# Early fusion kernel: image rows in 128-row blocks, edge filters of the first two images as band matmuls, and a rebuilt first-batch chain

## The diff under test

- Row r of an image lies in partition r mod 128, block r div 128. Loads and stores then move one row (1 KB) at a time, where a pair of rows (2 KB) lay together before. `gray` has three planes (up, here, down), and a shift of rows has six DMAs instead of four.
- The filters of images 0 and 1: for each filter and dx one band matrix (three diagonals), made by one ScalarE and two VectorE operations, and one matmul for each block; a fourth matmul with three rows adds the row across the seam of the two blocks, which a DMA brings.
- The first-batch chain has another order on every engine: loads, constants, folds, mix, blend, norm tiles shared by VectorE and ScalarE, w0 and w2, and the tokens and statistics of image 1 behind x2_low(0).
- In every batch: `hT` is made in one operation, `mid` is made from PSUM with folded constants, the sign of s0 is put on x2 and not on w0, and the mixer output reads its weights from zT without a stride.

```diff
-                sp.dma_start(img[:, par], x[n].rearrange("c (p j) w -> p c j w", j=2)).then_inc(ld_img[par].sem, 16)
+                sp.dma_start(img[:, par], x[n].rearrange("c (j p) w -> p c j w", p=P)).then_inc(ld_img[par].sem, 16)
...
+            def load_seam(n):
+
+                wait(sp, gray_sum, n, 2)
+                for slot, row in ((0, gray[0:1, n, 1, 1, 0:D]), (1, gray[P - 1:P, n, 1, 0, 0:D])):
+                    three = bass.AP(row.tensor, row.offset, [list(row.ap[0]), [1, 3], [1, D]])
+                    sp.dma_start(seam[:, n, slot], three).then_inc(seam_rows[n], 16)
...
+            for c in range(3):
+                sp.dma_start(img[:, 0, c], x[0, c].rearrange("(j p) w -> p j w", p=P)).then_inc(ld_colour[c], 16)
             sp.sem_inc(st_out.sem, st_out.start)
-            sp.dma_start(rows_all[:], row_pack.partition_broadcast(P)).then_inc(ld_row, 16)
-            for c in range(3):
-                sp.dma_start(img[:, 0, c], x[0, c].rearrange("(p j) w -> p j w", j=2)).then_inc(ld_colour[c], 16)
-            sp.dma_start(cols[:], col_pack).then_inc(ld_col, 16)
-            sp.wait_ge(cleared, 1)
+            load_image(1, 1)
+            sp.wait_ge(h0_clear, 1)
             load_text(0)
-            load_image(1, 1)
+            load_seam(0)
             sp.dma_start(w_in[:], w_pack.rearrange("(f p) n -> p f n", p=P)).then_inc(ld_win, 16)
+            sp.dma_start(k1_raw[:], k1.rearrange("(f p) n -> p f n", p=P)).then_inc(ld_k[1], 16)
+            load_seam(1)
+            sp.wait_ge(gray_clear, 4)
+            sp.dma_start(k0_raw[:], k0.rearrange("(f p) n -> p f n", p=P)).then_inc(ld_k[0], 16)
...
# ScalarE, before the loop
+            band_middle(0, 0)
+            gray_first(0, 0)
+            band_middle(0, 1)
+            band_middle(0, 2)
+            for dx in range(3):
+                band_middle(1, dx)
...
+            gray_first(1, 1)
+            edge_fold_first(0, 0)
+            edge_fold_first(0, 1)
+            act.wait_ge(aff_set, 2)
             act.wait_ge(ld_k[1], 16)
             w1_convert(0, 2)
+            normalize_text_first()
...
+            to_feature_major(0, 0, done=NF)
...
+            middle_tap(0, 0)
+            act.wait_ge(first_hT, 1)
+            middle_tap(0, 1)
+            edge_fold_first(1, 0)
             gate_state(0)
             gate_u(0)
-            gate_g(0, Q[0])
+            gate_g(0)
             w1_convert(2, NH)
+            normalize2_text_first()
+            edge_fold_first(1, 1)
+            act.wait_ge(sgn_set, 2)
             x2_high(0)
             normalize(1, 1)
...
# VectorE, before the loop, from the tokens of image 0 on
+            norm1_stats_first(0, 2)
+            for j in range(2):
+                tokens_first(0, j)
+                dve.wait_ge(first_tok, j + 1)
+                norm1_stats_first(0, j)
             moments_first(0, ln1, st1, mom1)
             norm1_variances(0, 1)
-            tap_matrices(1, 1)
             norm1_bias(0, 0)
             normalize_first(0)
             residual_bias(0, 0)
+            second_half_feature_major()
+            mix_before(0, 0, first=True)
+            mix_after(0, 0)
+            mix_before(0, 1, first=True)
+            mix_after(0, 1)
             norm1_residual(0)
-            dve.wait_ge(ld_col, 16)
-            middle_tap_first(0)
-            mix_before(0, 0)
-            middle_tap_first(1)
-            mix_after(0, 0)
-            mix_before(0, 1)
-            mix_after(0, 1)
+            scan_states(0)
             dve.wait_ge(ld_k[0], 16)
-            V.tensor_tensor(w0[:], k0_raw[:, 0:NF], k0_raw[:, NF:2 * NF], ALU.subtract).then_inc(w0_part, 1)
-            scan_states(0)
-            tokens_done(1)
-            dve.wait_ge(w0_part, 1)
-            V.tensor_scalar(w0[:], w0[:], sgn[:, 0:1], None, ALU.mult).then_inc(w_ready[0], 1)
-            blend(0, Q[1])
-            norm1_stats(1)
-            residual(0, 0)
+            w0_half(0)
+            blend_first()
+            dve.wait_ge(h1_clear, 1)
+            residual(0, 0, out_psum=A)
             norm2_stats(0, 0)
             moments_first(0, ln2, st2, mom2)
             norm2_variance(0, 1)
-            moments_first(1, ln1, st1, mom1)
-            norm1_variances(1, 1)
+            w0_half(1)
             norm2_bias(0)
             normalize2_first()
             x2_low(0)
+            for j in range(2):
+                tokens_first(1, j)
+            norm1_stats_first(1, 2)
+            for j in range(2):
+                norm1_stats_first(1, j)
+            moments_first(1, ln1, st1, mom1)
+            norm1_variances(1, 1)
             norm1_bias(1, 1)
             residual_bias(1, 1)
-            dve.wait_ge(ld_k[2], 16)
-            V.tensor_scalar(w2[:], k2_raw[:], 2.0, -1.0, ALU.mult, ALU.add).then_inc(w_ready[2], 1)
             norm1_residual(1)
...
# TensorE
+            def conv_rows(n, c, j, dx):
+                mm(Q[j][:, c, 0:D], band[:, c, dx], gray[:, n, 1, j, dx:dx + D], start=(dx == 0), stop=False)
+
+            def conv_seam(n, c, j):
+                mm(Q[j][:, c, 0:D], seam_w[:, c, j], seam[:, n, j], start=False, stop=True).then_inc(first_conv, 1)
...
-                        lhs = zT[:, k, t:H:2] if t < 2 else zT[:, k, H:S]
+                        lhs = zT[:, k, t * P:t * P + rows]
...
-            keep_busy(11)
+            keep_busy(13)
             wait(pe, gray_sum, 0, 2)
-            mm(Q[0][:, 1, 0:D], identw[:, 0:P], gray[:, 0, 2, 1:D + 1], start=True, stop=True)
-            mm(Q[0][:, 1, D:2 * D], identw[:, 2:P + 2], gray[:, 0, 1, 1:D + 1], start=True, stop=True).then_inc(first_rows, 1)
-            pe.wait_ge(tap_diag0, 6)
-            pe.wait_ge(tap_mats[0], 6)
-            conv_first(0, 0)
+            for dx in range(3):
+                pe.wait_ge(band_set, dx + 1)
+                for j in range(2):
+                    conv_rows(0, 0, j, dx)
+            pe.wait_ge(seam_w_set, 2)
+            pe.wait_ge(seam_rows[0], 32)
+            for j in range(2):
+                conv_seam(0, 0, j)
+            pe.wait_ge(band_set, 6)
+            for j in range(2):
+                for dx in range(3):
+                    conv_rows(0, 1, j, dx)
+                conv_seam(0, 1, j)
             wait(pe, gray_sum, 1, 2)
-            conv_first(1, 0)
-            pe.wait_ge(tap_diag1, 9)
-            pe.wait_ge(tap_mats[1], 3)
-            conv_first(1, 1, (0,))
-            transposes(norm, norm_ok, 0, pe_t1)
-            pe.wait_ge(tap_mats[1], 6)
-            conv_first(1, 1, (1,))
+            pe.wait_ge(first_abs, 2)
+            for dx in range(3):
+                for j in range(2):
+                    conv_rows(1, 0, j, dx)
+            transposes_first(norm, first_norm, norm_ok, pe_t1)
...
             state_inputs(0)
             u_inputs(0)
+            g_inputs(0, (0,))
             pe.wait_ge(ld_wout, 48)
-            wait(pe, edge_abs_ok, 1, 2)
-            g_inputs(0, Q[0], (0,))
-            state_output(0, Q[1])
-            g_inputs(0, Q[0], (1,))
-            mixer_output(0)
-            keep_busy(15)
-            transposes(norm2, norm2_ok, 0, pe_t2)
+            state_output(0)
+            g_inputs(0, (1,))
+            mixer_output(0, blended=(4, 6), dst=A)
+            for dx in range(3):
+                conv_rows(1, 1, 1, dx)
+            conv_seam(1, 1, 1)
+            keep_busy(8)
+            transposes_first(norm2, first_norm2, norm2_ok, pe_t2)
```

More of the change, by code:

```diff
@@ L128, in early_fusion_kernel @@
         gray_b = sb("gray_b", [P, 2, D])
-        gray = sb("gray", [P, 2, 4, D + 2])
+        gray = sb("gray", [P, 2, 3, 2, D + 2])
         edge = [sb(f"edge{c}", [P, 2, D]) for c in range(2)]
@@ L199, in early_fusion_kernel @@
         ld_k = [sem(f"ld_k{i}") for i in range(3)]
-        cleared = sem("cleared")
+        h0_clear = sem("h0_clear")
         ident_set = sem("ident_set")
[L202 to L211, removed]
-        first_conv = sem("first_conv")
+        gray_clear = sem("gray_clear")
+        hT_clear = sem("hT_clear")
+        h1_clear = sem("h1_clear")
+        pow_const = sem("pow_const")
+        seam_clear = sem("seam_clear")
+        seam_w_set = sem("seam_w_set")
+        seam_rows = [sem(f"seam_rows{n}") for n in range(2)]
+        taps_set = sem("taps_set")
+        band_mid = sem("band_mid")
+        band_up = sem("band_up")
+        band_set = sem("band_set")
+        sgn_set = sem("sgn_set")
+        aff_set = sem("aff_set")
+        mag_set = sem("mag_set")
+        s_set = sem("s_set")
+        mid_const = sem("mid_const")
+        first_conv = sem("first_conv")
+        first_abs = sem("first_abs")
+        first_tok = sem("first_tok")
+        first_norm = sem("first_norm")
+        first_hT = sem("first_hT")
+        first_norm2 = sem("first_norm2")
         w_ready = [sem(f"w_ready{i}") for i in range(3)]
@@ L219, in early_fusion_kernel @@
         ld_txt = sig("ld_txt", 1, 16)
```

(172 more changed lines are left out.)

168 lines of the change are left out of this document (92 added, 76 removed).

## What the kernel has to compute

```python
gray  = einsum('bchw,c->bhw', x, (0.2989, 0.587, 0.114))
edges = conv2d(gray, [sx, sx.T], padding='SAME')        # two 3x3 Scharr filters
h = concat([abs(edges).sum(1) / 2, txt], axis=1)        # (8, 333, 256)
# mixer on xn = layernorm(h):
m = depthwise_conv3(layernorm(xn) * ln_g + ln_b) + mix_b   # over the tokens
u, xs = tanh(m @ Wi + bi), tanh(m @ Wsin + bsin)
decay, select = sigmoid(m @ Wd + bd), sigmoid(m @ Wsel + bsel)
states = scan(decay * state + (1 - decay) * xs)
y = select * states @ Wso + bso;  g = sigmoid(m @ Wg + bg)
h = h + xn + (g * y + (1 - g) * u) @ Wout + bout
# binary network on layernorm(h): weights are +1 or -1
h0 = 2 * relu(s0 * concat([x2, -x2]) @ (2 k0 - 1))      # 512 -> 1024
h1 = 2 * relu(s1 * h0 @ (2 k1 - 1))                     # 1024 -> 1024
out = h + s2 * h1 @ (2 k2 - 1)                          # 1024 -> 256
```

## Baseline

| | |
|---|---|
| time, median of 3 | 355.82 us |
| profiled execution, span | 353.6 us |
| PE busy | 344.6 us (97%) |
| DVE busy | 274.1 us (78%) |
| ACT busy | 163.0 us (46%) |
| POOL busy | 24.1 us (7%) |
| PE in the chain of waits that ended last | 88% |
| granted PE clock | at least 0.9 in all slices |

### Its profile

How to read it: one execution, slowest core, us unless ns; L and a number is a source line. 1 busy time by engine, 2 the same in 40 slices (tenths; PEclk the granted TensorE clock), 3 DMA queues, 4 the chain that set the end, 5 groups by cost and what they waited for, 6 DMA issues and landing times.

```text
span 353.6 us, 6180 instructions
## 1 busy us (share of the span) xinstructions
PE 344.6 (97%) x2244; PEld 244.2 (69%) x2244; DVE 274.1 (78%) x596; ACT 163.0 (46%) x296; POOL 24.1 (7%) x35
## 2 busy tenths in 40 slices
PE   6999899999999999999999999999999999999996
PEld 5874766678666876678666876678666876678665
DVE  3999799986999779986999779986999773445212
ACT  4566895207732485207732485207732465033110
POOL 4020200020000200020000200020000200000000
PEclk9999999999999999999999999999999999999999
DMA  7911013001300013001300012001100010001001
GB/s 209 321 26 75 0 26 104 2 1 49 105 16 1 0 62 104 0 0 48 105 14 0 0 62 104 0 0 48 29 0 0 2 39 3 0 0 40 2 0 39
DMA packets 11303, 14.45 MB, mean 41 GB/s; under 512 B 2132, under 2 KB 6936, under 8 KB 11288
## 3 DMA queue, kind: packets, MB, share of 16 engines
q1 hardware_dynamic: 11288, 14.25, 12.7%
HBM read 9.96 MB, written 2.73 MB: 36 GB/s over the span
## 4 chain that ended last, share of the span: by engine, by line
PE 88%; DVE 6%; DMA 2%; POOL 1%; issue 1%; ACT 1%; DVEq 0%; POOLq 0%; SPq 0%
PE psQ L967 25%; PE psQ L968 24%; PE psQ L1011 12%; PE psB L960 6%; PE psA L918 5%; PE psB L918 4%; PE psB L926 3%; PE psA L892 3%; DMA img<-in_x_dram 2%; PE psB L930 2%; PE psA L951 2%; PE psB L968 1%; PE psB L967 1%; DVE edge L579 1%; POOL gray L343 0%
## 5 line engine op out<-in xcount | busy, mean ns | idle before, releaser
L967 PE MATMUL psQ<-r0h,w 128*128 128x333 f16 x512 | 145.9, 304 | 0.0
L968 PE MATMUL psQ<-r0l,w 128*128 128x333 f16 x512 | 145.8, 304 | 0.0
L967 PEld LDWEIGHTS psQ<-r0h,w 128*128 128x128 f16 x512 | 49.5, 97 | 26.7 <-issue 3.7
L968 PEld LDWEIGHTS psQ<-r0l,w 128*128 128x128 f16 x512 | 49.5, 97 | 24.0 <-issue 1.3
L566 DVE SCALAR_TENSOR_TENSOR edge<-gray,taps,edge 128x512 f32<-128x512 f32 x96 | 65.6, 747 | 0.2
L724 DVE SCALAR_TENSOR_TENSOR r1l<-psQ,r1h 128x666 f16<-128x666 f32 x32 | 27.2, 851 | 33.0 <-ACT r1h L452 33.0
L452 ACT ACTIVATE r1h<-psQ 128x666 f16<-128x666 f32 x32 | 23.2, 724 | 61.9 <-PE psQ L968 61.9
L1011 PE MATMUL psQ<-w,r1h 128*128 128x256 f16 (+1 forms) x192 | 42.8, 273 | 0.0
L1011 PE MATMUL psQ<-w,r1l 128*128 128x256 f16 (+1 forms) x192 | 42.8, 272 | 0.0
L409 ACT ACTIVATE norm<-h,nmr,rs 128x256 f32<-128x256 f32 x21 | 11.1, 591 | 53.4 <-DVE nmr L708 53.4
L352 POOL TENSOR_TENSOR rs<-var,neg_half 128x3 f32<-128x3 f32 x16 | 13.6, 865 | 223.4 <-DVE var L624 223.4
(11 more groups left out here) (116 smaller groups left out, 485.6 us busy)
## 6 DMA issues: line engine op xcount, KB each, us to landing
img<-in_x_dram SPq DMA_DIRECT2D x7, 768.0 KB, 4.6
out_dram<-outb SPq DMA_DIRECT2D x8, 256.0 KB
gray<-gray SPq DMA_DIRECT2D x12, 112.0 KB, 2.1
k_raw<-in_L_ffn_k_dram SPq DMA_DIRECT2D x1, 1024.0 KB, 10.4
img<-in_x_dram SPq DMA_DIRECT2D x3, 256.0 KB, 4.7
w_in<-in_w_pack_dram SPq DMA_DIRECT2D x1, 704.0 KB, 8.1
h<-in_txt_dram SPq DMA_DIRECT2D x8, 77.0 KB
out_dram<-outb SPq DMA_DIRECT2D x8, 77.0 KB
```

The source lines that it names most:

```text
L967: mm(dst, lhs, high[:, k, 0:S], start=first, stop=False)
L968: return mm(dst, lhs, low[:, k, 0:S], start=False, stop=last)
```

## Measured

The edit hardly moved the run time (-0.45%).

The changed kernel took 354.78 us (median of 20 executions, 353.34 to 357.55), the kernel before 356.93 us beside it (median of 20, 355.55 to 358.30). The ratio is 0.9955, with a 95% interval of 0.9938 to 0.9973: 0.45% faster, about 1.6 us; the medians themselves are 2.15 us apart. The profiled execution of the changed kernel has a span of 352.9 us, against 353.6 us before. That understates the gain, because TensorE ran at half clock (1.2 in place of 2.4 GHz) for 3.4 us in this execution (21.8 to 25.2) and at full clock throughout in the profiled one of before.

The account below looks back on a forecast made before the run. PE, busy 97% of the span, was taken as the limit, so only an earlier first x2 matmul could gain, less any gap behind it. 355.8 - 4.1 + 3.7 - 0.4 = 355.0 us, range 352.4 to 357.4.

Parts of the forecast that it names:

- in the other batches PE's work is the same: Batches after the first: PE's work unchanged; contiguous mixer-output weight reads and one-row stores worth some tenths at most, put at -0.4 us.
- The contiguous reading of zT: Mixer output in the other batches: contiguous weight reads, together with one-row stores, were put at -0.4 us.
- The first x2 matmul moves from 44.10 to about 40.0: First-batch chain: earlier gray and moments, fewer normalised tiles and new orders start x2 sooner, entered as -4.1 us.
- The band matmuls: First-batch filters: gray at about 7.4, then sixteen fp32 matmuls at about 0.43 us each, until about 14.4; moments near 15.8.
- about 1 more: First-batch chain: two normalised tiles instead of three, and the residual moved behind the mix, give about 1 us more.
- 0.9 was to be lost: First-batch chain: new blend and mixer order returns about 0.5 us, two folds on ScalarE ahead of x2h about 0.4.
- The term for the new gap: Behind the first x2 matmul: image 1's late normalisation opens 3.2 us of PE idle, plus about 0.5 in layer 2; +3.7.
- The slower way: Start: k1 issued after gray, its conversions ahead of the text normalisation, seam rows queued; 2.5 us delay gives 357.5; slower 0.18.

## Looking back

### Why the prediction was right, and where its steps were wrong

The prediction was 355.0 us with a range of 352.4 to 357.4; 354.78 was measured. The total was right by luck, twice over. First, two large errors cancelled: the steady steps gained 3.7 us more than forecast, and the first-batch chain 2.8 us less. Second, the forecast gain was 0.8 us from a kernel at 355.82, and the measured one is 2.15 us from the same kernel at 356.93.

At full clock the account closes: the first x2 matmul comes 1.3 us earlier, the seven steps with a mixer lose 4.1 us, the first of them takes 3.5 us longer than the later ones, and the end takes 0.1 more. That is -1.9 us; the fastest executions of the two kernels are 2.2 us apart (353.34 and 355.55).

**The main cause of the measured gain is a reordering that the prediction passed over.** In each batch, the mixer's state inputs now do both features' full-width matmuls first and the narrow ones after them. Put alone into the kernel before, this took every full step from 39.79 to 39.17 us and the fastest execution from 355.30 to 351.19 us (ratio of the times 0.9843). Undone in the changed kernel it gave 39.79 us again and 357.7 us, slower than before. The failed step is "in the other batches PE's work is the same", priced at -0.4 us; measured, 6 x 0.63 + 0.35 = 4.1 us. The list of PE's matmuls is indeed the same, but not what stands between them. These matmuls lost two changes of weight shape at 0.17 us each, 0.35 us. Its first gate also began 0.6 us earlier, and with it VectorE, which stands in a fixed order up to zT; that took away another 0.22 us for which TensorE had waited for zT. The trace of before had both: alternating rows of 128*128 and 128*64 weights, and VectorE waiting 0.54 us for the gate's result. The Trainium skill, page TensorEngine Tiling (Array Packing), section Key Properties, says that changing the tiling mode drains TensorE; the trace agrees, with 0.17 us for a change between 128 and 64 columns.

**The contiguous reading of zT, which the prediction named for the steady gain, is worth nothing.** With the stride put back the mixer output's twelve matmuls still took 2.75 us a step, and the kernel 354.93 us.

**"The first x2 matmul moves from 44.10 to about 40.0" failed in size: it came at 43.94, and at 42.78 in an execution at full clock.** These terms are off.

- The band matmuls. Gray was ready at 7.91, not 7.4, and the sixteen matmuls ended at 16.12, not 14.4; the moments began at 17.56, not 15.8. Four matmuls took 2.12 us (13.93 to 16.05), not 1.7: the three with 128 rows and the one with three rows are two shapes, and each change costs about 0.2 us. It is the same kind of cost as in the state inputs, and the prediction missed it in both places.
- The power. The prediction left out that half of w0 is made beside GpSimd's power for the second normalisation. The power took 1.76 us in place of the 0.85 before, and 0.86 again with w0 made elsewhere, which put the first x2 matmul at 41.85. The Trainium skill, page SBUF — State Buffer, section Who interferes with whom, says that a VectorE instruction with two SBUF inputs contends with a GpSimd instruction that reads SBUF; the trace agrees, since this w0 operation subtracts one half of k0 from the other, and both lie in SBUF.
- The clock. In the profiled execution TensorE ran at half clock from 21.8 to 25.2, across the matmuls ahead of the state inputs. The first gate started 1.35 us earlier than before (26.93 against 28.28); in the run with w0 made elsewhere, at full clock, 2.54 us earlier (25.74). So the stretch cost 1.2 us.
- Two smaller terms missed in opposite directions. From the moments to the first gate "about 1 more" was forecast, and 0.2 measured at full clock. From the gate to x2, 0.9 was to be lost, and 0.3 was, once the power is set aside.

**The term for the new gap was right.** Image 1's token sums, statistics and moments behind x2l put its normalisation 3.86 us after the first x2 matmul (3.9 predicted), and the last quarter of layer 1 at 7.00 (7.15 predicted). The first step took 3.46 us more than the later ones (42.62 against 39.16; 3.7 predicted). With image 1's statistics put ahead of x2l PE was never idle in that step, and the kernel took 353.19 us.

**The slower way did not come about.** k1 arrived at 16.8 us, its two conversions ended at 19.2, and the text tile's normalisation began at 19.47, beside VectorE's at 19.41. It cost nothing.

So a large rebuilding of the start brought 1.3 us at full clock (0.2 in the profiled execution) and cost 3.5 us at the hand-over to the steady loop, and a reordering inside one small function paid for it seven times. The kernel before with that reordering alone is 2.1 us faster than the whole change when the fastest executions are compared (351.19 and 353.34), and 3.3 us by the medians (351.45 and 354.78), of four and twenty executions with unequal shares of half clock.

### What to carry to other kernels

When PE is the limit, read the order of its weight shapes: group matmuls of one shape, as a change of shape cost 0.17 us here, and put first the group that an engine with a full, fixed program waits for, since its whole sequence moves with it. Price every edit inside the loop body before the prologue, for it is multiplied by the number of steps, and an early start is worth only what the first steady step can take: ask what work was pushed behind that point and who waits for it next.

### What the runs showed of the hardware that was not expected

- A stretch at half clock falls at various places of the chain in different executions. One window of the changed kernel, and one of the kernel before with the grouping alone:

```profile
22.00:25.20 3.20, 3.20 (x8) 2.12 (x8) 3.03 (x6) 2.33 (x4) 0.70 (x1) 0.50 0.11 35
```

```profile
8.90:12.30 3.40, 3.40 (x9) 2.70 (x9) 2.72 (x5) 2.60 (x9) 0.00 (x0) 0.50 1.07 366
```

  In the first, PE had been idle for 0.97 us shortly before (up to 19.88), in the second for 2.1 us up to its first matmuls on gray. Of the changed kernel's 20 executions, the five with a mean clock of 0.999 or more have a median of 353.51 us, and the eleven at 0.995 one of 354.79: 1.3 us, against a measured gain of 2.15 us. The idle time does not settle it: in the run with w0 made elsewhere PE was idle for 0.97 us at the same place (up to 19.86), and kept the full clock from there to the first x2 matmul. What brings the fall on stays open.
- GpSimd's conversion of w2 also held VectorE up in the first batch: the first mix operation took 0.95 us with the conversion running from 20.80 to 22.70, and 1.92 us in the run with zT read with a stride, where k2 landed later and the conversion ran from 21.91 to 23.81; otherwise it takes 0.56 us.
